# LayerNorm statistics at position 0, deviation at 1, and an early turn through the FFN's bank in a fused attention and FFN kernel

### Which function is being tuned?

```python
def attn(x, Wq, Wkv, Wproj):          # T = 2048, C = 1024, 16 heads, 4 KV heads, d = 64
    q, (k, v) = heads(x @ Wq.T), heads(split(x @ Wkv.T))
    q = q / (norm(q) + 1e-6); k = k / (norm(k) + 1e-6)
    q, k = rope(q), rope(k)
    scores = q @ k.T / sqrt(d), masked to the last 512 positions
    return (softmax(scores) @ v) @ Wproj.T

def ffn(x, w1, b1, w2, b2):           # width 4096
    return relu(x @ w1 + b1) @ w2 + b2

x = x + layernorm(attn(layernorm(x)))
x = x + layernorm(ffn(layernorm(x)))
```

### What was edited?

The statistics of the first LayerNorm of tile `i + 2` go from the end of position 2 to the start of position 0 on VectorE, ahead of the copies of the values and the sums. The reciprocal deviation goes from position 3 to position 1 on ScalarE. In slots 0 to 5, TensorE turns the rows of tile `i + 2` at position 4 into bank FB; in the others it does so at position 9 into bank DQ0, as before. VectorE's copy of the turned rows stays at position 9.

```diff
+F_START = F_LAG
...
-        t1_ps = DQ0[:, :].bitcast(BF16)
+        t1_dq = DQ0[:, :].bitcast(BF16)
+        t1_fb = FB[:, :].bitcast(BF16)
+        def t1_bank(j):
+            return t1_fb if 2 <= j < F_START + 2 else t1_dq
...
 # TensorE, t1(j)
-                if j >= 2:
+                if 2 <= j < F_START + 2:
+                    e.wait_ge(S["v_qkn"], 4)
+                    e.wait_ge(S["v_t1"], j)
+                elif j >= 2:
                     e.wait_ge(S["v_qkn"], 3 * j - 1)
-                if j >= 3:
                     e.wait_ge(S["v_pj"], 2 * (j - 2))
+                t1_ps = t1_bank(j)
...
-                if p == 9 and j + 1 < NTILES:
+                if p == (4 if i < F_START else 9) and j + 1 < NTILES:
                     t1(j + 1)
...
 # ScalarE, piece(i, p)
-                if p == 3 and i + 2 < NTILES:
+                if p == 1 and i + 2 < NTILES:
                     rstd_of(1, i + 2)
...
 # VectorE
-                e.tensor_copy(lnT[j % 2][:, :], t1_ps[:, :]).then_inc(S["v_t1"], 1)
+                e.tensor_copy(lnT[j % 2][:, :], t1_bank(j)[:, :]).then_inc(S["v_t1"], 1)
...
+                if p == 0 and i + 2 < NTILES:
+                    ln1_stats(i + 2)
                 if p == 0 and j < NTILES:
                     values(j)
                 if p in (0, 1, 2) and j < NTILES:
                     sums(j, p)
-                if p == 2 and i + 2 < NTILES:
-                    ln1_stats(i + 2)
```

### What did one profiled run look like?

How to read it: one execution, slowest core, us unless ns; L and a number is a source line. 1 busy time by engine, 2 the same in 40 slices (tenths; PEclk the granted TensorE clock), 3 DMA queues, 4 the chain that set the end, 5 groups by cost and what they waited for, 6 DMA issues and landing times.

```text
span 1596.8 us, 23139 instructions; the slowest of 8 cores (1591.5 to 1596.8 us)
## 1 busy us (share of the span) xinstructions
PE 1479.6 (93%) x7328; PEld 637.6 (40%) x7328; DVE 812.0 (51%) x1522; ACT 681.1 (43%) x1145; POOL 129.6 (8%) x132
## 2 busy tenths in 40 slices
PE   3567799999999999999999999999999999999998
PEld 1222344444443443344444444344444444444443
DVE  2577766666566664666656665530033333333333
ACT  1345566666666555666666666654200000000000
POOL 2011101111011011101011010100000000000000
PEclk9688899999999999999999999999999999999999
DMA  9962121233434442121221212143244424543521
GB/s 175 176 139 80 43 103 67 80 93 105 133 93 103 123 127 85 67 80 67 99 88 66 80 67 82 64 169 148 83 155 174 173 88 171 185 147 117 184 80 40
DMA packets 35637, 175.69 MB, mean 110 GB/s; under 512 B 3984, under 2 KB 4000, under 8 KB 32064
## 3 DMA queue, kind: packets, MB, share of 16 engines
q1 hardware_dynamic: 31248, 113.78, 19.8%
q0 software_dynamic: 4272, 60.41, 15.4%
HBM read 133.81 MB, written 71.30 MB: 128 GB/s over the span
## 4 chain that ended last, share of the span: by engine, by line
PE 82%; ACT 4%; DMA 4%; DVE 3%; DVEq 3%; issue 2%; ACTq 1%; POOL 0%; SPq 0%; POOLq 0%
PE FB L497 23%; PE SS L563 14%; PE YS L563 14%; PE DQ L404 7%; PE YS L453 5%; PE SS L430 4%; PE DK L389 4%; PE DK L467 3%; PE DQ L467 3%; PE DQ L497 3%; DMA sb_xr<-x 2%; DVEq L659 2%; DMA sb_wq<-wq 2%; ACT sb_hst L616 2%; PE DQ L419 1%
## 5 line engine op out<-in xcount | busy, mean ns | idle before, releaser
L497 PE MATMUL FB<-sb_ln3T,sb_w 128*128 128x512 bf16 x1856 | 441.3, 381 | 26.8 <-ACT sb_hst L616 26.5
L598 ACT ACTIVATE sb_E<-SS 128x1024 bf16<-128x1024 f32 x280 | 286.2, 1022 | 132.3 <-PE SS L430 122.0
L497 PEld LDWEIGHTS FB<-sb_ln3T,sb_w 128*128 128x128 bf16 x1856 | 172.4, 98 | 232.0 <-issue 51.6
L572 ACT ACTIVATE sb_st<-sb_st,sb_epsc 128x1 f32<-128x1 f32 x128 | 37.3, 291 | 474.1 <-DVE sb_st L841 426.6
L616 ACT ACTIVATE sb_hst<-FB,sb_b1f 128x512 bf16<-128x512 f32 x216 | 147.0, 680 | 148.0 <-PE FB L497 147.7
L453 PE MATMUL YS<-sb_E,sb_VR 128*128 128x512 bf16 x560 | 158.9, 384 | 11.0 <-DVE sb_yT L747 7.6
L735 DVE TENSOR_TENSOR sb_E<-sb_E,sb_masks 128x1024 bf16<-128x1024 bf16 x112 | 77.4, 691 | 120.6 <-ACT sb_E L598 120.4
L404 PE MATMUL DQ<-sb_wq,sb_lnT 128*128 128x512 bf16 x512 | 127.1, 394 | 9.5 <-DMA sb_wq<-wq 5.6
L747 DVE TENSOR_TENSOR sb_yT<-YS,sb_rs 64x512 bf16<-64x512 f32 x128 | 88.1, 688 | 85.3 <-ACT sb_rs L607 84.4
L836 DVE TENSOR_TENSOR sb_w<-SS,sb_w 128x512 f32<-128x512 f32 x32 | 22.2, 692 | 189.3 <-PE SS L563 189.3
L430 PE MATMUL SS<-sb_qT,sb_KT 64*128 64x512 bf16 x560 | 111.0, 393 | 5.0 <-ACT sb_E L598 4.9
(11 more groups left out here) (93 smaller groups left out, 1486.8 us busy)
## 6 DMA issues: line engine op xcount, KB each, us to landing
hs<-sb_hst SPq DMA_DIRECT2D x56, 512.0 KB, 2.9
sb_xa<-x SPq DMA_DIRECT2D x32, 512.0 KB, 4.9
sb_xr<-x SPq DMA_DIRECT2D x32, 512.0 KB, 5.6
x1s<-sb_xr SPq DMA_DIRECT2D x32, 512.0 KB, 2.9
sb_w<-x1s SPq DMA_DIRECT2D x32, 512.0 KB, 4.3
sb_w<-hs POOLq DMA_DIRECT2D x4, 4096.0 KB, 17.7
y<-sb_w SPq DMA_DIRECT2D x32, 512.0 KB, 2.9
sb_hb<-hs POOLq DMA_DIRECT2D x3, 4096.0 KB, 16.9
```

What stands on the lines that cost most here:

```text
L497: ins = e.matmul(f_bank(f)[:, :], w1[:, off:off + 128], ln3T[sup % 2][:, c * 512:(c + 1) * 512], start=(c == 0), stop=(c == 7))
L598: e.activation(E[n % 4][:, :], SS[:, :], AF.Exp, scale=0.125).then_inc(S["a_exp"], 1)
```

### What were the times without the change?

| | before |
|---|---|
| time, median of 3 runs | 1600.09 us (1599.25 to 1600.23) |
| profiled execution, its own time | 1598.38 us |
| its span on the slowest core (core 6) | 1596.8 us |
| spans of all cores | 1591.5 to 1596.8 us |
| mean granted TensorE clock of the cores | 0.975 to 0.981 |
| TensorE matmul busy | 1479.6 us (93%) |
| VectorE busy | 812.0 us (51%) |
| ScalarE busy | 681.1 us (43%) |
| GpSimd busy | 129.6 us (8%) |

### Faster or slower?

Change in run time: -1.6%.

The changed kernel takes 1574.42 and 1574.71 us against 1599.67 us (median) before: a ratio of 0.9842, 95% interval 0.9825 to 0.9859, so 25.3 us less. Two more executions, in which one die ran at a granted clock of 0.81, are left out of the ratio.

A forecast was written before the change was run, and what follows sets the result against it. From the seventh tile slot on TensorE was taken to bound the kernel, waiting once a slot for the ReLU of position 3; 14.4 us plus about 3 us, summed as 17 us, gave 1583 us, range 1577 to 1592.

The forecast's parts named there:

- 24 slots at 0.6 us each, 14.4 us: Slots with FFN groups, less the two last: ReLU of position 3 comes 0.6 us earlier in each, 14.4 us.
- up to 0.74 us: ReLU of position 3 on ScalarE: could start at 412.74 us and not 413.48 us; 0.6 us taken for engine handover.
- all 24 slots priced alike: Every slot with FFN groups except the two last was given the same 0.6 us gain, 24 x 0.6 = 14.4 us.
- About 3 us in the six slots without FFN groups: Turning rows at position 4 and earlier statistics cut the 7.3 us kv wait for turned rows by about 3 us.
- The feared way, statistics pushing the norms back: Statistics at position 0 delay sums and norms, holding that ReLU 1 us more in 24 slots: near 1624 us; slower 0.03.

### Why was the prediction right in kind and short by a third?

The main cause of the outcome is the one foretold. In the kernel before, the ReLU of position 3 on ScalarE stood behind a wait for the first LayerNorm's statistics, which VectorE made at the end of position 2; the next FFN group on TensorE waited for that ReLU. With the statistics at position 0, waits of FFN groups fell from 26.5 to 10.5 us, and with the two moves alone (statistics and deviation, without the early turn) the kernel took 1578.95 to 1580.54 us, against 1599.67 us before and 1574.42 us with all of the change.

- **24 slots at 0.6 us each, 14.4 us.** Right in mechanism and nearly in size for the ordinary slots: most gain 0.61 to 0.63 us. The prediction took the wait for the statistics and the deviation's own activations as one delay of the ReLU, up to 0.74 us. With the deviation put back at position 3 and the statistics left at position 0, an ordinary slot still had a wait of 0.17 us, down from 0.80 us. There the statistics alone do it; in slot 16 the deviation counts too (a wait of 2.02 us with it put back, 1.57 us with all of the change, 2.41 us before).
- **The step that failed: all 24 slots priced alike, and by their waits alone.** Slots 16 to 20, where the second sequence starts with fewer attention steps, gained 7.2 us, not 3.0 us. With statistics and deviation at the old places in these five slots alone, the slots took 161.65 us, just what they had taken before (161.66 us), against 154.47 us with all of the change. Shorter waits make 4.0 us of the 7.2 us: those of FFN groups for the ReLU fell from 9.4 to 5.4 us there. The other 3.2 us is TensorE's clock, which the prediction put at nothing. Behind a wait of 2.41 us, eight matmuls of the kernel before ran at a granted clock of 0.53 (near 1.2 of 2.4 GHz) and took 3.43 us and not 1.89 us. With part of the waits in slots 16 to 19 filled by matmuls whose result was dropped, and nothing moved, slots 16, 17 and 19 of the kernel before became 3.2 us shorter together on all cores. The profile's page of the kernel before had the hint: 24 waits of 0.80 us are 19.2 us, and it has 26.5 us. Of the 7.3 us that were left over 5.4 us lay in these five slots, in waits of up to 2.41 us, and were never looked up.
- **About 3 us in the six slots without FFN groups.** Near in size, but by luck: 3.9 us on the slowest core. The prediction expected an early turn (TensorE's transposes of the normalised rows) to shorten the 7.3 us that the keys' and values' matmuls wait for the turned rows. In the same window that wait grew to 12.2 us. These matmuls wait for VectorE's copy of the turned rows, and the copy stayed at position 9: in slot 1 of the changed kernel the turn was over at 77.24 us, the copy ran from 92.19 to 92.87 us, and the matmuls started at 93.12 us. In the mean of the eight cores the six slots took 173.9 us before, 171.7 us with the two moves alone, and 170.0 and 171.0 us in two kernels with all of the change in them, with single cores between 168.0 and 173.3 us. Another kernel with the old order in these slots (the one with dropped matmuls in slots 16 to 19) took 175.9 us there, 2.0 us more than the kernel before, so the 0.7 to 1.7 us that are left for the turn are not resolved. On the slowest core TensorE's busy time in these slots fell by 2.0 us (117.5 to 115.5 us, the same matmuls) and its idle time by 1.9 us, so half of the 3.9 us is how fast the matmuls ran. The 0.65 us at the start, before the change can act, are chance.
- **The turn by itself is a loss.** With the turn alone the kernel took 1604.13 to 1606.42 us, slower than before: in slots 1 to 5 TensorE stood 18.5 us before a turn whose rows weren't there, against 1.3 us with all of the change. The parts don't add up singly; the prediction didn't ask what each would do without the other.
- **The feared way, statistics pushing the norms back.** It didn't come: VectorE's idle time before the mask took them, 2.24 us down to 0.73 us, and the norms still ended 0.26 us ahead of the FFN group (404.19 against 404.45 us).

In sum, on the slowest cores' spans, 23.9 us against 17.4 us: 4.2 us more from slots 16 to 20, 0.8 us more from the ordinary slots with FFN groups, 1.6 us more from the first six slots and the start. The times themselves differ by 25.3 us because the profiled execution of before lay 1.3 us under its median. The range ended at 1577 us and left no room for a slot that behaves otherwise than the one that was read.

The moves alone and all of the change differ by the early turn, and their times stay apart (1578.95 to 1580.54 us against 1574.42 and 1574.71 us). But most of the difference doesn't arise where the turn acts. Of the 4.5 us between the spans (1577.4 and 1572.9 us), 1.2 us lie up to the end of slot 5, 1.7 us in slot 19 and 1.6 us in slot 30. In slot 30 TensorE waits 2.37 us for VectorE on every core of both kernels. Behind it four matmuls ran at a granted clock of 0.51 with the moves alone and at 1.00 with all of the change:

```profile
1014.37 1.86 PE L453 MATMUL YS<-sb_E,sb_VR 128*128 128x512 bf16 x4 [2.37 <-DVE sb_yT L747]
```

```profile
1011.50 1.02 PE L465 MATMUL YS<-sb_E,sb_VR 128*128 128x512 bf16 x4 [2.37 <-DVE sb_yT L759]
```

So it was on all eight cores of each (1.72 to 1.87 us against 1.02 us). Six of eight cores with the moves alone took 33.3 us for slot 19; all eight with the full change took 31.6 us. Why one had the low clock there and the other not, with the same work in those slots, stays open. Against the kernel before only slot 19 counts: seven of its eight cores had 1.02 us in slot 30, but all eight had the low clock around slot 19. So 1.7 us of the gain is a low clock that stayed away for a reason that no run shows.

### What carries over to other kernels?

When one engine waits once a slot for a chain through two others, multiply the wait of one slot by the number of slots and hold it against the total on the page; what is left over lies in slots that differ, and these need a look of their own. A producer moved ahead pays at the place of its consumer, so a step that is pulled forward (here the turn) must come with what feeds it, or the in-order engine stands before it. A wait on TensorE can cost more than its length, since the matmuls behind it may run at the lower clock, as behind the 2.41 us here; an experiment that fills the wait prices that part by itself.

### What did the runs show of the hardware?

Behind a wait of 2.41 us the next eight matmuls ran at a granted clock of 0.53 and took 1.54 us longer; a wait of 1.57 us in the same slot of the changed kernel was followed by 1.00. With six dropped matmuls at the start of the 2.41 us the group behind it ran at 1.00, and the kernel with such extra work in four slots was 0.24% faster. The Trainium skill, page "TensorE: Matmul & The Clock Gate", section "Part 1: The HAM clock gate (the "warmup" mystery)", says that the array runs at 1.2 GHz or 2.4 GHz by how busy it has lately been; these traces agree, with 0.53 and 1.00.

The length of the wait alone doesn't settle it. In the kernel before, every core waits 2.41 us in slot 16; on five the group behind it is slow (slot 16 takes 31.2 us), and on three it is not (29.7 to 29.9 us), and the slow group comes in slot 17 (31.5 to 31.8 us). With the early turn alone, which acts in slots 0 to 5, one core had no slow group in slots 16 to 20: they took 158.43 us, as with the dropped matmuls (158.4 us). What else decides stays open.
